# Attention probabilities transposed by SBUF-to-SBUF DMAs and VectorE blocks instead of TensorE

## What was changed

The scaling of the probabilities and the transposes on TensorE go. Instead, once the four exponentials of a unit are done, SyncE issues 16 DMAs of 32 partitions x 2 KB that move the 32-partition groups of `probs` to their transposed places (`regroup`), VectorE transposes 32x32 blocks of that, 128x512 at a time (`block_t`), ScalarE copies the high part and GpSimd subtracts for the low part. The inverse sums are stored to DRAM and loaded back as one row on all partitions; VectorE multiplies the finished weighted sum by it (`mix_f`), and GpSimd makes the low part of that product too. The pipeline is one unit deeper (weighted sum of u-2, and output after it), and the loop runs two more iterations to drain. The query latents are spilled to DRAM, 1.5 MB for a batch, and loaded back into two buffers, one load for every two units, on ScalarE's queue. Each unit's iteration also issues one of the zero stores that were made eight at a time; the batches are projected in another order, keys are permuted to suit the blocks, the folds have their own PSUM bank, and the head's weights come in two loads.

```diff
+FOLDS = {4: ("M", 0), 5: ("N", 0), 6: ("M", 1), 7: ("N", 1)}
+END = UNITS + 5
...
+    inv_dram = nc.dram_tensor("inverse_sums", [2, P * QT], F32, kind="Internal").ap()
+    cq_dram = nc.dram_tensor("cq_latents", [B, P, 2 * KQ * S], F32, kind="Internal").ap()
...
-        cqT = sb("cqT", [P, 2, KQ, B * S], F32R, latents)
+        cqT = sb("cqT", [P, 2, 2, KQ, S], F32R, latents)
...
-        probs = sb("probs", [P, QT, S], F32, mid)
-        pT = sb("pT", [P, 2, 2, QT, S], F32R, mid)
+        probs = sb("probs", [P, 2, G, QT, P], F32, mid)
+        regroup = sb("regroup", [P, 2, G, QT, P], F32, mid)
+        block_t = sb("block_t", [P, QT, S], F32, mid)
+        pT = sb("pT", [P, 2, QT, S], F32R, mid)
+        mix_f = sb("mix_f", [P, S], F32, mid)
         mixT = sb("mixT", [P, 2, 2, 2, S], F32R, mid)
+        inv_row = sb("inv_row", [P, 2, S], F32, mid)
...
+            for b in range(B):
+                sp.wait_ge(proj_split, proj_no["latent", b, KQ])
+                sp.dma_start(cq_dram[ORDER[b]], f32(cqT[:, b % 2])).then_inc(cq_spilled[b % 2], 16)
...
+            def iteration(u, lap):
+                if has(u):
+                    slot = u % 2
+                    sp.wait_ge(exp_done, QT * (u + 1) + lap * (QT * LAP))
+                    sp.sem_inc(regrouping, 1)
+                    hold(sp, blocks_turned, QT * (u - 1) + lap * (QT * LAP))
+                    for d in range(G):
+                        for g in range(G):
+                            a = (g + d) % G
+                            sp.dma_start(regroup[32 * a:32 * a + 32, slot, g], probs[32 * g:32 * g + 32, slot, a]).then_inc(regrouped[slot], 16)
+                    sp.wait_ge(rowinv_ready, u + 1 + lap * LAP)
+                    sp.sem_inc(inv_storing, 1)
+                    hold(sp, inv_loaded[slot], 16 * (u // 2) + lap * (16 * LAP // 2))
+                    sp.dma_start(inv_dram[slot].rearrange("(p t) -> p t", t=QT), rowinv[:, QT * slot:QT * slot + QT]).then_inc(inv_stored[slot], 16)
+                if has(u - 1):
+                    slot = (u - 1) % 2
+                    sp.wait_ge(inv_stored[slot], 16 * ((u - 1) // 2 + 1) + lap * (16 * LAP // 2))
+                    sp.sem_inc(inv_loading, 1)
+                    hold(sp, mix_scaled, u - 2 + lap * LAP)
+                    sp.dma_start(inv_row[:, slot], inv_dram[slot].unsqueeze(0).to_broadcast([P, S])).then_inc(inv_loaded[slot], 16)
+                if 0 <= u < UNITS - LAP:
+                    sp.dma_start(sorted_dram[bass.ds((u + lap * LAP) * P, P), :].rearrange("p (k c) -> p k c", k=KD),
                                  zero_rows[:].unsqueeze(1).to_broadcast([P, KD, P])).then_inc(zeroed, 16)
-                if another:
-                    sp.wait_ge(att_split, splits["F", 6, 0] + PER_LAP * (pair - 1))
-                    load_head(2 * pair + 2)
-
-            with sp.Fori(1, LAPS - 1) as pair:
-                lap(pair)
-            lap(LAPS - 1, another=False)
-
-
-            sp.wait_ge(att_product, splits["Q", UNITS - 1, 0])
-            sp.dma_start(qkw_raw[:], qk_w).then_inc(mixw_loaded, 16)
-            sp.dma_start(qkb[:], qk_b).then_inc(mixw_loaded, 16)
+                    if u and u % LAP == 0:
+                        for kind, f in (("M", u - 2), ("N", u - 1)):
+                            sp.wait_ge(att_split, split_no("F", f, lap))
+                            sp.sem_inc(head_loading, 1)
+                            load_head(kind, 2 * (u // LAP + lap + 1))
+                    if u % LAP in (5, 6):
+                        sp.wait_ge(att_split, split_no("F", u - 1, lap))
+                        sp.sem_inc(head_loading, 1)
+                        load_head(fold_of(u - 1)[0], 2 * (u // LAP + lap) + 3)
...
+                x, v, w = u - 3, u - 2, u - 1
+
+                def block_low(t, j):
+                    pool.wait_ge(pt_high, QT * t + j + 1 + lap * (QT * LAP))
+                    pool.tensor_tensor(pT[:, 1, j, :], block_t[:, j], f32(pT[:, 0, j, :]), ALU.subtract).then_inc(pt_low, 1)
+
                 for s in range(QT):
-                    if has(u + 1):
-                        n = QT * (u + 1) + s
-                        pool.wait_ge(rowinv_ready, n + 1 + lap * (QT * LAP))
-                        pool.sem_inc(probs_begun, 1)
-                        pool.tensor_scalar(probs[:, s, :], probs[:, s, :], rowinv[:, n % 8:n % 8 + 1], None,
-                                           ALU.mult).then_inc(probs_ready, 1)
+                    if s == 0 and has(v):
+                        block_low(v, 3)
+                    if s == 1 and has(x):
+                        pool.wait_ge(mixT_high, x + 1 + lap * LAP)
+                        pool.tensor_tensor(mixT[:, x // 2 % 2, x % 2, 1, :], mix_f[:], f32(mixT[:, x // 2 % 2, x % 2, 0, :]),
+                                           ALU.subtract).then_inc(mixT_low, 1)
+                    if s and has(w):
+                        block_low(w, s - 1)
...
             def latent_high(b, m):
-                cols = slice(b * S, (b + 1) * S)
                 act.wait_ge(proj_product, proj_no["latent", b, m])
-                dst = ckvT[:, 0, cols] if m == 0 else cqT[:, 0, m - 1, cols]
+                if m:
+                    hold(act, cq_spilled[b % 2], 16 * (b // 2))
+                dst = ckvT[:, 0, ORDER[b] * S:(ORDER[b] + 1) * S] if m == 0 else cqT[:, b % 2, 0, m - 1, :]
...
+                x, v, w = u - 3, u - 2, u - 1
+
+                def block_high(t, j):
+                    act.wait_ge(blocks_turned, QT * t + j + 1 + tiles)
+                    hold(act, pv_product, QT * (t - 1) + j + 1 + tiles if t else 0)
+                    copy(pT[:, 0, j, :], block_t[:, j]).then_inc(pt_high, 1)
+
                 for s in range(QT):
-                    if has(u):
-                        act.wait_ge(att_product, split_no("T", u, s, lap))
-                        copy(pT[:, u % 2, 0, :, s * P:(s + 1) * P],
-                             bank[2 + s % 2][:].rearrange("p (k c) -> p k c", k=QT)).then_inc(att_high, 1)
                     if has(u + 1):
                         n = QT * (u + 1) + s
+                        if s == 0 and has(u - 1):
+                            act.wait_ge(regrouped[(u - 1) % 2], 16 * G * G * ((u - 1) // 2 + 1) + lap * (16 * G * G * LAP // 2))
                         act.wait_ge(negmax_ready, n + 1 + tiles)
 
-                        act.activation(probs[:, s, :], bank[s % 2][:], ACT.Exp, bias=negmax[:, n % 8:n % 8 + 1],
-                                       accum_out=rowsum[:, n % 8:n % 8 + 1]).then_inc(exp_done, 1)
+                        act.activation(probs[:, (u + 1) % 2, :, s, :], bank[s % 2][:].rearrange("p (a k) -> p a k", a=G), ACT.Exp,
+                                       bias=negmax[:, n % 8:n % 8 + 1], accum_out=rowsum[:, n % 8:n % 8 + 1]).then_inc(exp_done, 1)
+                    if s == 0 and has(v):
+                        block_high(v, 3)
+                    if s == 1 and has(x):
+                        act.wait_ge(mix_scaled, x + 1 + lap * LAP)
+                        hold(act, out_ready, QT * (x // 2 - 1) + lap * (QT * LAP // 2))
+                        copy(mixT[:, x // 2 % 2, x % 2, 0, :], mix_f[:]).then_inc(mixT_high, 1)
+                    if s and has(w):
+                        block_high(w, s - 1)
                     if s == 2 and has(u + 2):
                         q = u + 2
-                        act.wait_ge(att_product, split_no("Q", q, 0, lap))
+                        act.wait_ge(att_product, split_no("Q", q, lap))
                         act.activation(qT[:, q % 2, 0, :], bank[4][:], ACT.Identity,
                                        bias=qb_now[:, q % 2:q % 2 + 1]).then_inc(att_high, 1)
+                        if q % 2 and q // 2 + 2 < VISITS:
+
+                            visit = q // 2 + 2
+                            act.dma_start(f32(cqT[:, visit % 2]), cq_dram[visit % B]).then_inc(cq_loaded[visit % 2], 16)
                     if s == 3 and fold_of(u):
                         kind, j = fold_of(u)
-                        act.wait_ge(att_product, split_no("F", u, 0, lap))
-                        fold_high_part(kind, j, (u // LAP + lap + 1) % 2, bank[4]).then_inc(att_high, 1)
-                    if s == 3 and has(u - 1):
-                        v = u - 1
-                        act.wait_ge(att_product, split_no("V", v, 0, lap))
-                        copy(mixT[:, v // 2 % 2, v % 2, 0, :], bank[5][:]).then_inc(att_high, 1)
+                        act.wait_ge(att_product, split_no("F", u, lap))
+                        fold_high_part(kind, j, (u // LAP + lap + 1) % 2, bank[2]).then_inc(att_high, 1)
...
-            def invert(n, lap):
-                dve.wait_ge(exp_done, n + 1 + lap * (QT * LAP))
-                dve.reciprocal(rowinv[:, n % 8:n % 8 + 1], rowsum[:, n % 8:n % 8 + 1]).then_inc(rowinv_ready, 1)
-
             def iteration(u, lap):
                 tiles = lap * (QT * LAP)
-                q, v = u + 2, u - 1
```

(166 more changed lines are left out.)

65 lines of the change are left out of this document (30 added, 35 removed).

## The program it belongs to

```python
c_kv = _lin(hidden_states, W_DKV_w, W_DKV_b)          # 128 latents per row
k = _lin(c_kv, W_UK_w, W_UK_b).reshape(b, s, H, D)
v = _lin(c_kv, W_UV_w, W_UV_b).reshape(b, s, H, D)
c_q = _lin(hidden_states, W_DQ_w, W_DQ_b)             # 384 latents per row
q = _lin(c_q, W_UQ_w, W_UQ_b).reshape(b, s, H, D)
...
scores = jnp.einsum('bqhd,bkhd->bhqk', q, k) * scale
probs = jax.nn.softmax(scores, axis=-1)
attn = jnp.einsum('bhqk,bkhd->bqhd', probs, v).reshape(b, s, H * D)
output = _lin(attn, W_O_w, W_O_b)
...
x = x + attention(layernorm(x)); x = x + cross_attention(layernorm(x), ctx); x = x + experts(layernorm(x))
```

## The kernel as it stood

| | |
|---|---|
| median of 3 runs | 1557.81 us (1557.3 to 1558.1) |
| profiled execution: its time, its span | 1555.7 us, 1553.9 us |
| TensorE busy, share of the span | 1467.1 us, 94% |
| VectorE | 899.0 us, 58% |
| ScalarE | 677.8 us, 44% |
| GpSimd | 605.6 us, 39% |
| chain that ended last, by engine | PE 72%, DVE 8%, DMA 7%, ACT 6% |
| mean granted TensorE clock | 0.981 |

### One profiled run, no edit

The page is one execution under the profiler, slowest core; times in us unless marked ns, Lnnn a source line. Parts: engine busy times, 40 slices in busy tenths (PEclk is TensorE's granted clock), DMA queues, the critical chain, the costliest instruction groups (busy, mean ns, idle before and its releaser), DMA issues.

```text
span 1553.9 us, 24482 instructions
## 1 busy us (share of the span) xinstructions
PE 1467.1 (94%) x7686; PEld 1238.0 (80%) x7687; DVE 899.0 (58%) x1823; ACT 677.8 (44%) x1426; POOL 605.6 (39%) x449
## 2 busy tenths in 40 slices
PE   4889999999999999999999988888999999999996
PEld 3667787887877878878778866778899888888995
DVE  5647666667666666666666668755533232323554
ACT  2345455555555555555555544433323444444221
POOL 0035454454444444444444761102452222331332
PEclk9999999999999999999999998997999999999998
DMA  4000202002002020020020100012451433352453
GB/s 166 16 1 1 85 1 70 16 0 69 15 0 84 0 69 15 0 69 15 3 66 1 35 14 14 1 57 87 160 191 64 165 136 135 125 182 83 148 162 108
DMA packets 61180, 102.19 MB, mean 66 GB/s; under 512 B 5617, under 2 KB 34289, under 8 KB 59730
## 3 DMA queue, kind: packets, MB, share of 16 engines
q1 hardware_dynamic: 45730, 48.54, 9.9%
q0 software_dynamic: 10080, 42.61, 7.8%
q10 hardware_dynamic: 5328, 10.49, 1.8%
HBM read 56.53 MB, written 36.70 MB: 60 GB/s over the span
## 4 chain that ended last, share of the span: by engine, by line
PE 72%; DVE 8%; DMA 7%; ACT 6%; issue 5%; POOL 1%; ACTq 1%; SPq 0%; DVEq 0%; POOLq 0%
PE bank L270 20%; PE bank L271 19%; PE bank L272 19%; PE bank L1304 6%; DMA picked<-sorted_rows,choice_row 4%; DMA rows<-sorted_rows 3%; DVE qT L906 2%; PE bank L1437 1%; ACT qT L740 1%; PE bank L1232 1%; ACT probs L735 1%; PE bank L1401 1%; PE bank L1229 1%; DVE xnT L903 1%; PE bank L1454 1%
## 5 line engine op out<-in xcount | busy, mean ns | idle before, releaser
L601 POOL TENSOR_SCALAR probs<-probs,rowinv 128x512 f32<-128x512 f32 x256 | 401.3, 1567 | 429.2 <-DVE rowinv L952 427.3
L688 ACT ACTIVATE pT<-bank 128x512 fp32r<-128x512 f32 x272 | 162.6, 599 | 362.3 <-PE bank L1304 353.1
L903 DVE SCALAR_TENSOR_TENSOR pT<-bank,pT 128x512 fp32r<-128x512 f32 x272 | 186.3, 685 | 63.6 <-ACT pT L688 63.6
L963 DVE TENSOR_REDUCE negmax<-bank 128x1 f32<-128x512 f32 x256 | 174.4, 681 | 58.0 <-PE bank L272 57.5
L735 ACT ACTIVATE probs<-bank,negmax 128x512 f32<-128x512 f32 x256 | 175.8, 687 | 36.8 <-DVE negmax L963 36.8
L270 PE MATMUL bank<-ew,xT 128*128 128x352 f32 (+1 forms) x544 | 182.2, 335 | 1.8 <-DVE xT L903 1.5
L272 PE MATMUL bank<-ew,xT 128*128 128x352 f32 (+1 forms) x544 | 176.4, 324 | 0.0
L271 PE MATMUL bank<-ew,xT 128*128 128x352 f32 (+1 forms) x544 | 176.1, 324 | 0.0
L1304 PEld LDWEIGHTS bank<-ident,probs 128*128 128x128 f32 x1024 | 126.7, 139 | 34.6
L1304 PE MATMUL bank<-ident,probs 128*128 128x128 f32 x1024 | 153.0, 271 | 0.0
L637 POOL TENSOR_TENSOR ew<-ew_raw,ew 128x1408 f32 (+5 forms) x29 | 65.0, 2266 | 190.6 <-ACT ew L688 190.6
(11 more groups left out here) (197 smaller groups left out, 3088.0 us busy)
## 6 DMA issues: line engine op xcount, KB each, us to landing
sorted_rows<-zero_rows SPq DMA_DIRECT2D x56, 256.0 KB, 3.3
ew_raw<-gate_up_w POOLq DMA_DIRECT2D x10, 1408.0 KB, 6.2
pack<-heads_w SPq DMA_DIRECT2D x16, 576.0 KB, 3.7
rows<-sorted_rows SPq DMA_DIRECT2D x36, 256.0 KB, 2.6
sorted_rows<-y_out ACTq DMA_DIRECT2D x36, 256.0 KB, 2.0
rows<-xn SPq DMA_DIRECT2D x32, 256.0 KB, 2.4
ew_raw<-down_w POOLq DMA_DIRECT2D x20, 256.0 KB, 6.6
resid<-x SPq DMA_DIRECT2D x4, 1024.0 KB, 11.5
```

Of the source, the lines that this page charges most:

```text
L601: pool.tensor_scalar(probs[:, s, :], probs[:, s, :], rowinv[:, n % 8:n % 8 + 1], None, ALU.mult).then_inc(probs_ready, 1)
L688: return act.activation(dst, src, ACT.Copy, scale=scale)
L903: return dve.scalar_tensor_tensor(dst, src, scale, f32(hi), ALU.mult, ALU.subtract)
L963: dve.tensor_reduce(negmax[:, n % 8:n % 8 + 1], bank[s % 2][:], AX.X, ALU.max, negate=True).then_inc(negmax_ready, 1)
```

## Expected

The prediction took TensorE to bound the attention loop: 1557.8 us, minus 113 for its transposes, plus 25 for fill, drain and first latent loads, gives 1470 us (1435 to 1530), with a chance of 0.85 for faster.

## On the chip

Run time went up by 3.4%.

| | before | after |
|---|---|---|
| median | 1557.6 us | 1610.4 us (1608.5 to 1611.4) |
| ratio, 95% interval | | 1.034 (1.033 to 1.035) |
| span of the profiled execution | 1553.9 us | 1606.9 us |

The change made the kernel 3.4% slower; 1470 us were forecast. The page of the kernel after, in part: the span, the busy time of the engines, the slices of TensorE, clock and DMA, and the chain that ended last.

What follows compares the result with a forecast made beforehand.

Steps and rivals of the forecast that it cites:

- TensorE bounds the loop at 3.23 us a tile, and its transposes cost 0.44 us a tile, 113 us in all: Attention loop: TensorE is busy 198.04 of 200 us; without transposes 2.79 us a tile, giving back about 113 us.
- Eighteen small DMAs and a zero store cost SyncE about 7 us a unit, and the regroup lands in time: SyncE's queue: 0.33 us a load, 0.95 us a zero store; regroup takes 8 to 9 us, so little waits.
- The strongest way to the other side: every DMA costs 0.95 us, 18 us a unit, 1910 us: SyncE's queue: 19 DMAs at 0.95 us set 18 us a unit, not 12.9; about 1910 us; chance of slower 0.12.
- VectorE stays near 2.2 us a tile: VectorE in the loop: block transpose and product replace two subtractions, so 2.18 us a tile stays near 2.2.
- No other wait has a term in the sum: Whole kernel: the sum held only 1557.8 us, minus 113 for transposes, plus 25 for fill, drain and first latent loads.
- Fill and drain cost 25 us: Deeper pipeline: TensorE waits for regroup, blocks and lows at fill and drain; with first spilled-latent loads, an estimated 25 us.

## Afterwards

### Why the prediction was wrong

**The cause of the slowdown.** SyncE's time for issuing DMAs. The change gives it 16 regroup issues a unit, one after the other at 0.63 us, and three more DMAs. With the loads of the heads' weights that comes to 13.2 us a unit in the middle of the loop; TensorE with its transposes had needed 12.9. With four of the 16 issues moved to ScalarE's queue, and nothing else changed, the kernel fell from 1610.4 to 1567.2 us, and between 500 and 700 us SyncE went from never waiting for exponentials to 31 us of such waits. The slowdown of 53 us lies nearly all in two places: the loop grew by 27 us, and its drain, treated in the last step below, by 25.

The Trainium skill, page "DMA: Bandwidth & Descriptors", section "Issuing engines are not separate DMA queues", says that starting DMAs from several engines saves only the sequencer's time, usually small beside the DMA itself. The trace agrees on what is saved, not on its weight here: one issue of 0.59 us is small beside a flight of 2.0 us, but flights overlap and issues of one engine don't, and 16 in a row were the pace.

**Step by step.**

- *TensorE bounds the loop at 3.23 us a tile, and its transposes cost 0.44 us a tile, 113 us in all.* The first half was right. The second was somewhat high. With four edits together (the zero stores moved out of the loop, four of 16 regroup issues on ScalarE's queue, block transposes with contiguous reads, and the query product's wait for the folds relaxed) the kernel took 1522.2 us. TensorE's busy time there was 90.4 us in 95, about a lap of eight units, where it had been 102.0 in a lap of 103: about 11 us a lap for an expected 14. Why it isn't 14 stays open.
- *Eighteen small DMAs and a zero store cost SyncE about 7 us a unit, and the regroup lands in time.* This is the step that failed. The price of each, 0.33 us, was read from one lone load of 576 KB; the regroup issues, 64 KB each, took 0.59 us and followed each other at 0.63. SyncE needed 13 us a unit, not 7, and so more than the 11.1 us that were forecast for TensorE's new pace. From its first issue to its last landing a unit's regroup took 12 us, not 8 to 9, and over the loop the exponentials waited 178 us for it and the block transposes 120 us. Standing in a row explains little of the price: a regroup issue at the head of its row took 0.53 us, so the row added 0.1, and the lone load was another kind of DMA. The kernel before held a nearer price, the 0.54 us of each of its zero stores. The rows for both, from the kernel after and the kernel before:

```profile
505.80 0.53 SPq L566 DMA_DIRECT2D regroup<-probs  x1
```

```profile
L530 SPq DMA_DIRECT2D sorted_rows<-zero_rows x56: 541/542/712, 157.9 to 782.9; - x56
```

The 2 us a unit by which SyncE passes 11.1 us come to 125 us over 64 units, an estimate of what it would cost if nothing else were in the way. The runs gave back less of the 140 us by which the forecast missed: 51 us with the zero stores out, the four issues moved and contiguous transposes, 37 more with the relaxed wait, and 52 us were still missing.
- *The strongest way to the other side: every DMA costs 0.95 us, 18 us a unit, 1910 us.* The right mechanism at the wrong price: the 0.95 us are a row of eight stores divided by eight, and an issue in it took 0.54; the rest is the loop's own instructions between two stores. What was missing is the break-even: with 19 DMAs a unit, at 0.68 us each SyncE already needs the 12.9 us of the kernel before, and that lies between the two prices that had been read. A chance of 0.12 for slower was too low.
- *VectorE stays near 2.2 us a tile.* Wrong, without effect. The block transposes took 1.10 us and the product with the inverse sums 1.04 us, where the subtractions that they replaced had taken 0.69, so that VectorE was busy for 152 us in 200 and not 135. Transposes with contiguous reads took 0.70 us, gave back 101.6 us of VectorE's time and left the kernel at 1617.2 us.
- *No other wait has a term in the sum.* One was needed, and it was hidden: the query product waits for the fold just ahead, 28 times and 49.4 us in the loop, where folds had cost 6.7 us of waits before. (A fold multiplies a head's weights for the units to come.) With this wait relaxed alone the kernel took 1616.2 us, no gain; with zero stores moved out, four regroup issues on ScalarE and contiguous transposes it took 1559.0 us, and with the relaxed wait on top 1522.2 us. The same edit was worth nothing behind the first wall and 37 us once that was gone.
- *Fill and drain cost 25 us.* About right in size, in part by luck: the loop's first query copy came 2.2 us later, and from the last one to the cross attention passed 24.8 us more. The reason given, a deeper pipeline that must empty, leaves out a part of it. Three rows tell that part, from the timelines of SyncE, ScalarE and TensorE of the kernel after:

```profile
943.24 0.42 SPq L595 DMA_DIRECT2D qkw_raw<-qk_w  x1
```

```profile
947.40 0.63 ACT L753 ACTIVATE qkw<-qkw_raw 128x512 fp32r<-128x512 f32 x1 [10.07 <-DMA qkb<-qk_b]
```

```profile
955.15 0.80 PE L294 MATMUL bank<-pT,ckv 128*128 128x512 f32 x1 [12.21 <-POOL pT L657]
```

SyncE's program loads the cross attention's weights and context behind its last regroup issue, at 943 us. ScalarE has their copy in its program ahead of the last units' high parts and stands idle for 10.07 us; GpSimd's lows come behind that, and TensorE stands idle for 12.2 us. Some of this the pipeline costs anyway: the last regroup issue ends at 942.1 us, lands 2 us later, and a transpose (1.1), a high (0.6) and a low (1.3) must follow. That would end at 947 us, and TensorE started at 955, so by estimate 8 us go to the order of the programs. No run changed that order.

**What of the idea holds.** Taking the transposes from TensorE pays in this kernel: with the four edits it took 1522.2 us, 2.3% less than before. The change as it was made spent the gain on an engine that had mostly been idle.

**What stays open.** Why an issue of 64 KB from SBUF to SBUF takes 0.59 us where a load of half a head's weights from DRAM takes 0.36. What the 52 us between 1522.2 and the forecast are in full. Which of the first three edits the last gain needs: they were tried alone and together, not in pairs. A version with 4 larger regroup DMAs a unit wasn't tried.

### What to carry to other kernels

When work moves to DMAs, make a budget for the engine that issues them as for any other: issues per unit times the price of one, held against the pace of the bounding engine. Take the price from a DMA as near in kind as the trace has, not from the cheapest, and read the issue itself apart from what a loop puts between two. If a trace shows two prices for an issue, work out the price at which the change breaks even; if it lies between them, the question is open. Behind the wall that a change builds there can be a second one, worth nothing until the first is gone: try edits together before one of them is dropped.

### What the runs showed of the hardware

- A DMA's issue time did not follow its bytes. In the median of the kernel after, regroups of 64 KB took 0.59 us (0.53 at the head of a row of 16, 0.63 from one start to the next), zero stores of 256 KB 0.64 us, and loads of half a head's weights (256 or 320 KB) 0.36 us. In the kernel before, zero stores in rows of eight took 0.54 us each and started about 1.0 us apart, eight in 7.60 us.
- A float32 block transpose of 128x512 took 1.10 us when it read every fourth element and 0.70 us when it read 32 in a row. The Trainium skill, page "SBUF — State Buffer", section "Door 1: The DMA port swizzle", says that SBUF is read in lines of 16 bytes and that an access which goes to a new line pays. A stride of four float32 does so with each element, and the two durations agree. The same note gives four float32 as the stride that is still free, and here a stride of four was not.
- After the 12 us without a matmul in the drain the granted clock was 0.50, 1.2 GHz (955 to 958 us), and matmuls took 0.63 us; in the stretch behind it was 0.99 and they took 0.40:

```profile
943.00:955.00 12.00, 0.00 (x0) 0.00 (x0) 5.23 (x6) 4.29 (x7) 3.50 (x2) 0.71 0.55 156
955.00:958.00 3.00, 2.85 (x7) 2.17 (x8) 1.12 (x1) 0.63 (x1) 3.00 (x4) 0.50 0.48 175
958.00:966.00 8.00, 6.80 (x28) 4.93 (x27) 2.35 (x3) 0.63 (x1) 8.00 (x7) 0.99 0.00 0
```
